# B rows spread by TensorE in the first step of a selective scan, filler products dropped, one decay moved behind the root

## The diff under test

In step 0 the B groups 0, 1 and 5 (seven rows) no longer come by DMA. TensorE multiplies F by a column of the identity that is broadcast over 128 columns, so that a row of F comes out on all partitions in PSUM (`spread`). VectorE copies it to SBUF for the second half of the channels (`spread_out`), and for the first half multiplies it in place by dt*u (`drive_spread`). The DMAs of step 0 are put in another order; the decay rates and the identity are loaded ahead of the projection weights; GpSimd takes piece 1's product with C ahead of its drive of piece 4, and VectorE its drive of piece 3 behind scan 2. In every step the decay of piece 9 is made behind the root of the next step's mean square and behind decay 4, not ahead of them. The filler products between the output projections are left out.

```diff
--- before.py
+++ after.py
@@ -37,6 +37,9 @@
 
 
 POOL_PIECES = (2, 4, 10)
+
+
+SELECTED = (0, 1, 5)
 DVE_PIECES = tuple(i for i in range(NP) if i not in POOL_PIECES)
 NPOOL, NDVE = len(POOL_PIECES), len(DVE_PIECES)
 
@@ -132,6 +135,7 @@
         later_in = sem("later_in")
         rows_stored = sem("rows_stored")
         b_in = [sem(f"b_in{g}") for g in range(NG)]
+        b_spread, b_copied = sem("b_spread"), sem("b_copied")
         c_in = [[sem(f"c_in{par}_{g}") for g in range(NG)] for par in range(2)]
         consts_set, zero_set, idle_set = sem("consts_set"), sem("zero_set"), sem("idle_set")
         pre_mm, pre_act = sem("pre_mm"), sem("pre_act")
@@ -217,18 +221,27 @@
                                  dram["bc"][f:f + 1, NS + n0:NS + n0 + n, t0:].broadcast_to([P, n, T - t0])
                                  ).then_inc(c_in[f % 2][g], 16)
 
-                for g in range(4):
-                    b_rows(g)
-                c_rows(0)
-                b_rows(4)
-                b_rows(5)
-                for g in range(1, NG):
-                    c_rows(g)
-
+                if f == 0:
+                    b_rows(2)
+                    c_rows(0)
+                    c_rows(1)
+                    b_rows(3)
+                    b_rows(4)
+                    for g in range(2, NG):
+                        c_rows(g)
+                else:
+                    for g in range(4):
+                        b_rows(g)
+                    c_rows(0)
+                    b_rows(4)
+                    b_rows(5)
+                    for g in range(1, NG):
+                        c_rows(g)
+
+            sp.dma_start(A[:], dram["al"]).then_inc(a_in, 16)
             proj_weights(0)
-            sp.dma_start(A[:], dram["al"]).then_inc(a_in, 16)
+            sp.dma_start(eye[:], dram["eye"]).then_inc(eye_in, 16)
             sp.dma_start(H[:, 1, SC:T], dram["xT"][:, 1]).then_inc(x_in[1], 16)
-            sp.dma_start(eye[:], dram["eye"]).then_inc(eye_in, 16)
             front_weights(1)
             front_weights(2)
             for f in range(STEPS):
@@ -311,8 +324,10 @@
                 if U > 0:
                     times_u(U, 1)
                 times_c(U, 0)
+                if U == 0:
+                    times_c(U, 1)
                 drive(U, 4)
-                for i in range(1, 7):
+                for i in range(2 if U == 0 else 1, 7):
                     times_c(U, i)
                 if U % B == 0 and 2 <= U // B + 1 < L:
                     if U // B + 1 > 2:
@@ -452,21 +467,22 @@
             act.wait_ge(consts_set, 1)
             square(0)
             rstd(0)
+            decay_rates()
             front_out(0)
-            decay_rates()
             act.wait_ge(a_ready, 1)
             decay(0, 0)
+            decay(0, 1)
             drive_input(0, 0)
-            decay(0, 1)
             for U in range(STEPS - 1):
                 f = U + 1
-                for i in (3, 5, 6, 2, 7, 8, 9):
+                for i in (3, 5, 6, 2, 7, 8):
                     decay(U, i)
                 square(f)
                 if U > 0:
                     residual(U - 1)
                 rstd(f)
                 decay(U, 4)
+                decay(U, 9)
                 drive_input(U, 1)
                 front_out(f)
                 decay(U, 10)
@@ -517,10 +533,30 @@
                 dve.wait_ge(reduce_done, U * NP + (h + 1) * NG)
                 nc.vector.tensor_tensor(yg[:, h, t0:], sz[:, U % 2, h, t0:], psY[:, t0:T], ALU.mult).then_inc(g_ready, 1)
 
+            def spread_out(g):
+
+                k = SELECTED.index(g)
+                n0, n = STARTS[g], SIZES[g]
+                dve.wait_ge(b_spread, k + 1)
+                nc.vector.tensor_copy(Bb[:, n0:n0 + n, :], flat(psY if g == NG - 1 else psB[g], n)).then_inc(b_copied, 1)
+
+            def drive_spread(g):
+
+                dve.wait_ge(b_copied, SELECTED.index(g) + 1)
+                dve.wait_ge(dtu_ready, 1)
+                bank = flat(psB[g], SIZES[g])
+                nc.vector.tensor_tensor(bank, bank, dtu[:, 0, 0:1, :].broadcast_to([P, SIZES[g], T]),
+                                        ALU.mult).then_inc(drive_done, 1)
+
             def drive(U, i):
 
                 h, n0, n = PIECES[i]
-                dve.wait_ge(b_in[i % NG], 16 * (U + 1))
+                if i % NG not in SELECTED:
+                    dve.wait_ge(b_in[i % NG], 16 * (U + 1))
+                elif U > 0:
+                    dve.wait_ge(b_in[i % NG], 16 * U)
+                else:
+                    dve.wait_ge(b_copied, SELECTED.index(i % NG) + 1)
                 dve.wait_ge(v_ready, U * NH + h + 1)
                 if U * NP + i >= 2:
 
@@ -573,9 +609,12 @@
                                     ALU.mult).then_inc(folded, 1)
             dve.wait_ge(consts_set, 1)
             normalise(0)
-            drive(0, 0)
+            spread_out(0)
+            drive_spread(0)
             scan(0, 0)
-            drive(0, 1)
+            spread_out(1)
+            drive_spread(1)
+            spread_out(NG - 1)
             for U in range(STEPS):
                 f = U + 1
                 if U > 0:
@@ -583,8 +622,11 @@
                 scan(U, 1)
                 if U > 0:
                     gate(U - 1, 1)
-                drive(U, 3)
+                if U > 0:
+                    drive(U, 3)
                 scan(U, 2)
+                if U == 0:
+                    drive(U, 3)
                 scan(U, 3)
                 if f < STEPS:
                     normalise(f)
@@ -626,11 +668,6 @@
                 for _ in range(n):
                     nc.tensor.matmul(psB[1][:, 0:BANK], data[:, 0:P], data[:, 0:BANK], start=True, stop=True)
 
-            def keep_busy(n):
-
-                for _ in range(n):
-                    nc.tensor.matmul(psP[0][:], ones[:], ip[:, 0, :], start=True, stop=True)
-
             pe.wait_ge(idle_set, 1)
             keep_warm(2)
             pe.wait_ge(pre_in, 16 * 3)
@@ -690,6 +727,17 @@
                 rows = slice(DTROW, DTROW + DR + 1)
                 nc.tensor.matmul(bank[:, 0:T], Wdt[rows, f // B, h * P:(h + 1) * P], F[rows, :],
                                  start=True, stop=True).then_inc(proj_done, 1)
+
+            def spread(g):
+
+                for n in range(STARTS[g], STARTS[g] + SIZES[g]):
+                    lo = (n - STARTS[g]) * T
+                    cuts = [lo] + [c for c in range(BANK, lo + T, BANK) if c > lo] + [lo + T]
+                    for a, z in zip(cuts, cuts[1:]):
+                        dst = psY if g == NG - 1 else psB[g]
+                        last = nc.tensor.matmul(dst[:, a:z], eye[0:BC, n:n + 1].broadcast_to([BC, P]), F[0:BC, a - lo:z - lo],
+                                                start=True, stop=True)
+                last.then_inc(b_spread, 1)
 
             def reduce(U, i):
                 h, n0, n = PIECES[i]
@@ -761,14 +809,16 @@
             dt_proj(0, 1)
 
             pe.wait_ge(eye_in, 16)
+            for g in SELECTED:
+                spread(g)
+
+            pe.wait_ge(b_copied, len(SELECTED))
             for U in range(STEPS):
                 f = U + 1
                 if U > 0:
                     reduce(U - 1, NP - 2)
                     reduce(U - 1, NP - 1)
                     out_proj(U - 1, 0)
-                    if f < STEPS:
-                        keep_busy(2)
                     out_proj(U - 1, 1)
                 if f < STEPS:
                     rms(f)
```

## The computation

```python
def mamba_block(x, ip_w, cw, cb, xp_w, dtp_w, dtp_b, A_log, Dp, op_w):
    xi, z = jnp.split(jnp.einsum('bsd,ed->bse', x, ip_w), 2, axis=-1)
    xi = silu(causal_conv4(xi, cw) + cb)                 # 256 channels
    dt, Bm, Cm = jnp.split(jnp.einsum('bse,fe->bsf', xi, xp_w), [8, 24], axis=-1)
    dt = softplus(jnp.einsum('bsr,er->bse', dt, dtp_w) + dtp_b)
    dA = jnp.exp(dt[..., None] * -jnp.exp(A_log))        # 256 x 16 decays per position
    dBu = dt[..., None] * Bm[:, :, None, :] * xi[..., None]
    h = dA * h + dBu                                     # scan over positions
    y = (h * Cm).sum(states) + xi * Dp
    return jnp.einsum('bse,de->bsd', y * silu(z), op_w)
p = silu(prepend_cond @ pre_w1) @ pre_w2
h = jnp.concatenate([p, x], axis=1)
for l in range(4):
    h = h + mamba_block(rmsnorm(h, norm_w[l]), ...)
x = rmsnorm(h, final_norm_w)[:, 64:, :]
x = attn(ln(x), ln(x)) + x                               # 16 heads of 64
x = attn(ln(x), context) + x
x = geglu_ff(ln(x)) + x
```

## Baseline

| | before |
|---|---|
| median of 3 runs, us | 440.69 (438.89 to 443.37) |
| the profiled execution's own time, us | 439.06 |
| its span, slowest core, us | 437.2 |
| cores, us | 433.9 to 437.2 |
| busy, us: PE, DVE, ACT, POOL | 381.1, 340.5, 273.6, 297.1 |
| granted TensorE clock, mean of the slowest core | 0.965 |
| 0 to 20 us: busy PE, DVE, ACT, POOL; granted clock | 15.65, 2.96, 7.49, 2.72; 1.00 |
| 20 to 30 us | 1.43, 2.64, 9.74, 5.12; 0.63 |
| 66 to 99 us (one step is about 32.6 us) | 31.39, 32.09, 24.55, 32.78; 1.00 |
| 297 to 437 us (the attentions and the feed-forward) | 121.05, 83.06, 65.48, 42.44; 0.98 |

### One profiled run, no edit

The page is one execution under the profiler, slowest core; times in us unless marked ns, Lnnn a source line. Parts: engine busy times, 40 slices in busy tenths (PEclk is TensorE's granted clock), DMA queues, the critical chain, the costliest instruction groups (busy, mean ns, idle before and its releaser), DMA issues. The chain is left out here.

```text
span 437.2 us, 5303 instructions; the slowest of 8 cores (433.9 to 437.2 us)
## 1 busy us (share of the span) xinstructions
PE 381.1 (87%) x1652; PEld 250.7 (57%) x1652; DVE 340.5 (78%) x372; ACT 273.6 (63%) x632; POOL 297.1 (68%) x192
## 2 busy tenths in 40 slices
PE   7706999999999999989989976996999989888696
PEld 3404565565565565555666664874566656556375
DVE  1149989999999999998999999963647666576814
ACT  4397398498489489489498587454564547325424
POOL 0266999999999999999999799661433344411210
PEclk9955999999999999999999999999899999999989
DMA  5699297199399496296185295003400000000000
GB/s 139 158 203 268 61 245 218 33 221 256 96 261 288 132 253 201 32 258 195 24 216 198 38 234 165 1 0 90 152 0 2 0 2 1 0 1 0 1 1 24
DMA packets 22355, 51.05 MB, mean 117 GB/s; under 512 B 3092, under 2 KB 11256, under 8 KB 22328
## 3 DMA queue, kind: packets, MB, share of 16 engines
q1 hardware_dynamic: 22328, 50.72, 44.3%
HBM read 50.13 MB, written 0.59 MB: 116 GB/s over the span
## 5 line engine op out<-in xcount | busy, mean ns | idle before, releaser
L282 POOL TENSOR_TENSOR hs<-hs,Cb 128x960 f32<-128x960 f32 (+1 forms) x96 | 180.6, 1908 | 15.9 <-DVE hs L548 11.6
L705 PE MATMUL psY<-hs,eye 128*128 128x320 f32 (+1 forms) x512 | 142.3, 428 | 0.6 <-POOL hs L282 0.6
L548 DVE TENSOR_TENSOR_SCAN hs<-dA,psB 128x960 f32<-128x960 f32 (+1 forms) x72 | 130.4, 1837 | 0.1
L705 PEld LDWEIGHTS psY<-hs,eye 128*128 128x128 f32 x512 | 98.0, 193 | 39.3 <-issue 4.8
L419 ACT ACTIVATE dA<-dt,A 128x319 f32<-128x319 f32 x184 | 85.7, 546 | 0.0
L528 DVE TENSOR_TENSOR psB<-Bb,psV 128x960 f32<-128x960 f32 (+1 forms) x72 | 70.0, 1001 | 15.4 <-DMA Bb<-bc_rows 15.1
L909 POOL TENSOR_TENSOR pr<-pr,rinv 128x512 f32<-128x512 f32 x32 | 33.3, 1042 | 47.7 <-DVE rinv L1378 47.6
L270 POOL TENSOR_TENSOR dB<-Bb,dtu 128x960 f32<-128x960 f32 x24 | 53.3, 2220 | 3.0 <-DMA Bb<-bc_rows 3.0
L548 DVE TENSOR_TENSOR_SCAN hs<-psB,dB 128x960 f32<-128x960 f32 x24 | 51.6, 2151 | 4.6 <-ACT psB L419 4.1
L1244 ACT ACTIVATE pr<-at_S,nmax 128x256 f32<-128x256 f32 x64 | 29.7, 473 | 19.5 <-DVE nmax L1372 19.5
L1384 DVE COPY prT<-at_T 128x512 f32<-128x512 f32 x32 | 22.0, 686 | 21.8 <-PE at_T L986 21.8
(11 more groups left out here) (183 smaller groups left out, 534.7 us busy)
## 6 DMA issues: line engine op xcount, KB each, us to landing
Bb<-bc_rows SPq DMA_DIRECT2D x40, 480.0 KB, 7.8
Cb<-bc_rows SPq DMA_DIRECT2D x30, 480.0 KB, 12.1
Cb<-bc_rows SPq DMA_DIRECT2D x10, 384.0 KB, 9.3
big<-in_cw SPq DMA_DIRECT2D x4, 512.0 KB, 8.5
Bb<-bc_rows SPq DMA_DIRECT2D x8, 160.0 KB, 9.4
wq<-in_wq SPq DMA_DIRECT2D x2, 512.0 KB, 10.6
wo<-in_wo SPq DMA_DIRECT2D x2, 512.0 KB, 12.1
Cb<-bc_rows SPq DMA_DIRECT2D x6, 160.0 KB, 14.3
```

What stands on the lines that cost most here:

```text
L282: nc.gpsimd.tensor_tensor(hs[:, r, 0:n, t0:], hs[:, r, 0:n, t0:], Cb[:, U % 2, n0:n0 + n, t0:], ALU.mult).then_inc(z_done, 1)
L548: nc.vector.tensor_tensor_scan(hs[:, (U * NP + i) % HRING, 0:n].rearrange("p n t -> p (n t)"), decays, drive, 0.0, ALU.mult, ALU.add).then ...
L705: last = nc.tensor.matmul(psY[:, t0:T], eye[:], hs[:, (U * NP + i) % HRING, m, t0:], start=False, stop=(n0 + m == NS - 1))
```

## On the chip

The kernel now needs 1.3% less time.

The changed kernel takes 432.74 us, the median of 4 runs (431.49 to 434.16), against 439.79 us for the kernel before in the same series (4 runs). The ratio is 0.9865, with a 95% interval of 0.9835 to 0.9895: about 5.9 us less (4.6 to 7.3). The two medians lie 7.1 us apart; the text goes by the ratio and its interval. The profiled execution took 432.51 us; its cores span 426.8 to 430.7 us, against 433.9 to 437.2 us. Ratios and intervals leave out executions in which some cores had a clearly lower granted clock than the rest: 2 of 4 of the kernel with the later steps' part alone (464.95 and 469.57 us), 3 of 26 of the kernel before beside the experiments, and all nine of the kernel with the filler out and decay 9 ahead of the root, which therefore has no ratio and whose trace is read on cores that were spared.

The account below looks back on a forecast made before the run. VectorE was taken to set the pace where the change acts; 1.3 us from the first step and 3.7 us from later steps made 5.0 us, so 440.7 - 5.0 = 435.7 us, with a range of 432 to 440 us.

Parts of the forecast that it names:

- 4.1 us of waits: Later steps: scan 4 waits for decay 4 in 7 waits; nearly all of the 4.1 us goes, perhaps 3.7.
- both edits move decay 4 ahead: Later steps: decay 9 behind the root and no fillers each move decay 4 ahead by more than the 0.6 us wait.
- The way to the other side: Without fillers TensorE's clock falls, 1.5 us in each of seven steps, about 446 us; slower by over 1%: chance 0.09.
- 1.3 us was forecast for the B rows spread by TensorE: First step: VectorE starts 4.0 us earlier, pays 2.8 us for copies; net about 1.3 us, second scan near 30.5.
- the six passes that it counted for group 0: First step: spreading group 0 on TensorE takes six passes of 320 columns, about 1.8 us.
- the sum: Whole kernel: 1.3 us from the first step and 3.7 us from the later steps, 5.0 us in all.
- may hand back a little: Later steps: GpSimd, almost as full as VectorE, may return a little, so perhaps 3.7 of the 4.1 us is gained.

Follow-up runs that it names:

- later steps' part alone: Kernel before with decay 9 made behind the root and the filler left out, B still by DMA in the first step; ratio 0.9918.
- first step's part alone: Changed kernel with decay 9 again ahead of the root and the filler put back; 438.13 us, ratio 0.9982.

## Review

### Why the prediction was right

The forecast was 435.7 us, 5.0 us less than before; measured were 432.74 us, 5.9 us less than before by the ratio (4.6 to 7.3). Of the 3.0 us between 435.7 and 432.74, 0.9 us lie in the kernel before, which measured 439.79 us in the series of the result and 440.69 us in the one that the forecast started from. The main cause is the one that was named, and its parts can now be sized.

**Main cause: one late wait in each later step, gone.** Before, VectorE waited 0.6 us for decay 4 and 0.2 us for the root of the next step's mean square. Behind both stood the square of the output projection, which had two obstacles that ended together: ScalarE made nine decays until 104.44 us, and TensorE ran its filler (1.88 us) ahead of the last product of that projection until about 104.2 us. With both out of the way a step lasts 31.79 us instead of 32.60 (one step on one core apart); six such steps give 4.9 us. The prediction had 4.1 us of waits and counted nearly all of it. With these two edits alone in the kernel before, it ran 3.6 us faster (2.2 to 5.0, from two executions), in the same steps of 31.79 us.

**The prediction said that both edits move decay 4 ahead: only the pair does.** Before, the square starts 1.99 us behind the start of the scan of piece 2. In the changed kernel with the filler put back it starts 1.86 us behind it, a step lasts 32.49 us, and the kernel was 4.0 us slower than the changed one. In the changed kernel with decay 9 put back ahead of the root and no filler it starts 2.00 us behind it, and a step lasts 32.60 us where the clock holds. With both edits it is 0.63 us. The two obstacles ended together, so taking one away left the other; and the filler alone could not go, for the reason that follows.

**The way to the other side was real, and moving decay 9 closed it.** The prediction named the clock as its strongest rival: without fillers it might fall in each step and cost about 10 us; this was held unlikely, since only about 1 us of gap is left. In the changed kernel the gap is 1.08 us and the clock stays at 1.00. With decay 9 ahead and no filler the gap is 2.44 us, and the granted clock over the next 5 us is 0.66 (the lower of the two levels, 1.2 GHz, for most of it), with a step of 33.98 us; with the filler added to that kernel the gap is 0.72 us and the clock 1.00. That is 1.4 us for each step in which the clock falls, near the 1.5 us at which the prediction had put it. It fell behind 21 of 24 such gaps. The kernel took 457.11 us, 18 us more than before; 4.7 us of this show on cores 0 to 3, and in the trace the rest came on two cores whose granted clock was 0.81 for over 100 us, which no run explains. The page "TensorE: Matmul & The Clock Gate" of the Trainium skill, section "HAM oscillation — how this bites in real kernels", describes this pattern, a loop whose recurring gaps send the clock down each time. The trace of the kernel with decay 9 ahead and no filler agrees with it in kind, though its gap is shorter than those that the section describes. So the filler was no waste in the kernel before: it is the shorter gap ahead of the root's product that makes it one.

**First step: 1.3 us was forecast for the B rows spread by TensorE, 0.7 to 1.1 came.** VectorE starts at 23.04 us (forecast 23.3), pays 2.8 us for three copies (forecast 2.8), and its second scan starts at 30.72 (forecast 30.5; the six passes that it counted for group 0 are eight, since one of the three rows is cut in two at the end of a PSUM bank), 1.05 us earlier than before on the slowest cores and 0.65 us in the medians of the eight. Not all of the first wait was the DMA's: on three of the eight cores of the kernel before, ScalarE's copy of dt*u came last (VectorE starts at 25.66 to 26.09 us there). Between the multiplication and the first scan 0.61 us are lost to ScalarE's decay 0, which the sum had left out. With the first step's part alone the kernel was 0.8 us faster (1.7 faster to 0.1 slower), and 1.23 us by the slowest core of its trace.

**Left out of the sum, about 1.1 us.** In the first step, too, decay 9 no longer stands ahead of the square, so decay 4 is made earlier. In the medians of the eight cores the scan of piece 4 is 1.8 us earlier, 1.1 us more than the second scan (0.5 us more on the slowest cores). Putting decay 9 behind the root, with the filler left in, moved that scan from 39.93 to 38.71 us in the kernel with the spread (1.2 us in the medians too), and the time by 1.1 us. The slowest cores also differ in the first gate's wait for psY, 1.21 us instead of 2.00, but in the medians it is 1.15 and 1.17 us: that is a difference of cores, not of kernels.

**What was handed back: 0.4 us was forecast, 1.1 us it was on the slowest core.** "GpSimd is almost as full as VectorE and may hand back a little" held, in one step. In the fifth GpSimd also folds the last layer's weights (2.42 us), ends its drive of piece 10 late, and VectorE waits 1.71 us instead of 0.57; over the eight cores it waits 0.58 to 1.97 us (median 1.1), so 0.6 us more than before in the middle. With that folding cut to almost nothing, the wait is gone.

By the medians of the eight cores: 1.8 (first step to scan 4) + 4.9 (six steps) - 0.6 (GpSimd) = 6.1 us, of 6.7 us by which scan 4 of the eighth step starts earlier; 0.6 us lie in small differences that no run takes apart. Against the forecast, the later steps gave 0.8 us more than the 4.1 us of waits and the first step's 1.1 us had been left out; GpSimd took back 0.2 us more and the spread gave 0.7 us less. That the forecast of 5.0 us came within 1 us of the ratio's 5.9 us is in part luck: these errors partly cancel.

### What to carry to other kernels

Where an instruction is held by two others that end within about a quarter of a microsecond of each other, try the pair: either edit alone looks worthless, and here one alone cost 4.7 us even on the cores that fared best. Filler work on TensorE is to be judged by the gap that it covers, on the trace of the kernel as it will be: here it could go once the gap was short, and not before. A term of a sum that is read from the slowest core of each trace can be a difference of cores: compare the medians of all cores before naming it. When the pacing engine gets a step shorter by 2 to 3%, look for the one step in which the second-fullest engine has extra work.

### What the runs showed of the hardware that was not expected

In the kernel with decay 9 ahead of the root and no filler, TensorE stood idle for 2.44 us once in each step, and on core 0 the granted clock over the 5 us behind the gap was 0.66. In the kernels whose gap was 1.08 or 0.72 us it was 1.00. The same gap did not always bring the fall: three of 24 left the clock at 1.00, and the step behind core 2's third gap then lasted 32.60 us instead of 33.98. The cost was 4.7 us on cores 0 to 3 (437.6 to 441.0 us against 433.9 to 436.1 us in the trace of the kernel before). On cores 4 and 5 of that trace the granted clock was 0.81 from 165 to 297 us, while cores 6 and 7 of the same die kept 0.95 to 1.00; why was not tried.
